# A recurrent scan step whose TensorE outputs are split into two halves in two PSUM banks

## The edit

TensorE forms a step's outputs in two passes over all eight feature chunks: half 0 (output chunks 0 to 3) into PSUM bank 0, half 1 (chunks 4 to 7) into bank 1, with 128 columns to a matmul and 64 matmuls to a step. The first pass starts on the first half of the state and waits for the second half at its fifth chunk. VectorE transposes each half with an instruction of its own and runs four scans, one for each half and batch row. The scans write straight into a history of 384 steps, `y_h`, from which the next step's weights, the decay product and the output projection read; GpSimd's copy is gone. The gate scale `ga`, until now multiplied into two copies of the output weights, is applied by GpSimd to the projection's result. A step without a unit has four spare matmuls in place of six, into other PSUM banks, and some such steps have none.

```diff
 KA = 4
 K0, KN = (0, KA), (KA, KC - KA)
...
     def yi(k, b):
-        return 8 * b + k
+        h = int(k >= KA)
+        return 2 * K0[h] + KN[h] * b + k - K0[h]
+
+    def yrow(k, b):
+        return (2 * yi(k, b) + 1) * RL
...
-    def hist_gpsimd(gp, t):
-        h0 = (t // 128 % 3) * YH + (t % 128) * 16
-        gp.wait_ge(s_y, 2 * (t + 1))
...
-        gp.tensor_scalar(y_fm[:, h0:h0 + 16], y_s[:, 32 * (t % 4) + 1:32 * (t % 4) + 32:2],
-                         1.0, None, op0=ALU.mult).then_inc(s_hist, 1)
...
     def att_gpsimd(gp, c, i):
+        gp.tensor_tensor(tp, tp, ga_rep[:, b * D + hh * 512:b * D + (hh + 1) * 512], op=ALU.mult)
         gp.wait_ge(s_xa, 2 * c + b + 1)
-        gp.tensor_tensor(xs, xs, tmpo[:, (i % 2) * 512:(i % 2 + 1) * 512], op=ALU.add).then_inc(s_wev, 1)
+        gp.drain()
+        gp.tensor_tensor(xs, xs, tp, op=ALU.add).then_inc(s_wev, 1)
...
+    def turn_vector(ve, t, h):
+        ve.wait_ge(s_mb if h else s_ma, t)
+        ve.transpose(s_tp[:, 16 + 32 * K0[h]:16 + 32 * (K0[h] + KN[h])],
+                     ps_sc[:, 512 * h:512 * h + 32 * KN[h]]).then_inc(s_tb if h else s_ta, 1)
+
+    def scan_vector(ve, t, h):
+        for b in range(NB):
+            m, n = 2 * K0[h] + KN[h] * b, KN[h]
+            y0 = 2 * m * RL + t % RL
+            sn = ve.tensor_tensor_scan(y_h[:, y0:y0 + (2 * n - 1) * RL + 1:RL],
+                                       s_tp[:, 32 * K0[h] + b:32 * K0[h] + b + 32 * n - 15:16],
+                                       s_cst[:, 2 * m:2 * (m + n)], 0.0, ALU.mult, ALU.add)
+            if b == NB - 1:
+                sn.then_inc(s_yb if h else s_ya, 1)
+
     def step_vector(ve, t):
-        ve.tensor_tensor(s_dec[:], y_s[:, prev:prev + 32], dec2[:], op=ALU.mult)
+        ve.tensor_tensor(s_dec[:, 1:32:2], y_h[:, y1:y1 + 30 * RL + 1:2 * RL], dec2[:], op=ALU.mult)
         ve.drain()
...
         ve.tensor_tensor(s_cst[:], s_dec[:], uv_st[:, uv:uv + 32], op=ALU.add)
-        if t >= 4:
-            ve.wait_ge(s_hist, t - 3)
-        ve.wait_ge(s_mm, t)
-        ve.transpose(s_tp[:, 16:272], ps_sc[:, o:o + 256])
-        ve.drain()
-        for g in range(2):
-            ve.tensor_tensor_scan(y_s[:, cur + 16 * g:cur + 16 * g + 16],
-                                  s_tp[:, g:g + 241:16], s_cst[:, 16 * g:16 * g + 16],
-                                  0.0, ALU.mult, ALU.add).then_inc(s_y, 1)
+        turn_vector(ve, t, 0)
+        turn_vector(ve, t, 1)
+        ve.wait_ge(s_ta, t)
+        scan_vector(ve, t, 0)
+        ve.wait_ge(s_tb, t)
+        scan_vector(ve, t, 1)
         ve.drain()
...
     def step_tensor(te, t):
-        for k in range(KC):
-            if k == 0:
-                te.wait_ge(s_y, 2 * t)
-            yk = prev + 2 * k + 1
-            for j in range(4):
-                mm = te.matmul(ps_sc[32 * j:32 * j + 2, o:o + 256], y_s[:, yk:yk + 17:16],
-                               wrT[:, k * D + 256 * j:k * D + 256 * (j + 1)],
-                               start=(k == 0), stop=(k == KC - 1), skip_group_check=True)
-                if k == KC - 1 and j == 3:
-                    mm.then_inc(s_mm, 1)
+        for h in range(2):
+            for k in range(KC):
+                if h == 0 and k == 0:
+                    te.wait_ge(s_ya, t)
+                if h == 0 and k == KA:
+                    te.wait_ge(s_yb, t)
+                yk, kb = yrow(k, 0) + (t - 1) % RL, 2 * RL * KN[int(k >= KA)]
+                for j in range(4):
+                    c0 = k * D + 256 * j + 32 * K0[h]
+                    mm = te.matmul(ps_sc[32 * j:32 * j + 2, 512 * h:512 * h + 32 * KN[h]],
+                                   y_h[:, yk:yk + kb + 1:kb], wrT[:, c0:c0 + 32 * KN[h]],
+                                   start=(k == 0), stop=(k == KC - 1), skip_group_check=True)
+                    if k == KC - 1 and j == 3:
+                        mm.then_inc(s_mb if h else s_ma, 1)
...
-    def spare_tensor(te, t):
-        o = 512 * ((t + 1) % 2) + 256
-        for i in range(6):
-            te.matmul(ps_sc[:, o:o + 256], wgT[:, i * 128:(i + 1) * 128], wrT[:, i * 256:(i + 1) * 256],
+    def spare_tensor(te, w, po):
+        if w < 2 or (w == 2 and po < 2) or 22 <= po < 66:
...
+            o = ps_p[:, 1536:1792]
...
+        else:
+            return
+        for i in range(4):
+            te.matmul(o, wgT[:, i * 128:(i + 1) * 128], wrT[:, i * 256:(i + 1) * 256],
                       start=True, stop=True, skip_group_check=True)
...
-            for k in range(KC):
-                ve.tensor_tensor(woT[:, (b * KC + k) * D:(b * KC + k + 1) * D], woF[:, k * D:(k + 1) * D],
-                                 ga_rep, op=ALU.mult)
```

More of the change, by code:

```diff
@@ L28 @@
 Q_AT = 8
+KA = 4
+K0, KN = (0, KA), (KA, KC - KA)
 def build_program():
@@ L60, in build_program @@
     wgT = A("wgT", [128, KC * D], BF16)
-    woT = A("woT", [128, NB * KC * D], BF16)
+    woT = A("woT", [128, KC * D], BF16)
+    ga_rep = A("ga_rep", [128, NB * D], F32)
     gb_rep = A("gb_rep", [128, NB * D], F32)
@@ L71, in build_program @@
     modc = A("modc", [128, 64], F32)
-    dec2 = A("dec2", [128, 32], F32)
+    dec2 = A("dec2", [128, 16], F32)
     id_b = A("id_b", [128, 128], BF16)
@@ L105, in build_program @@
     lnbb = gb_rep
-    ga_rep, lst_b, rowt = wmodf[:, 0:D], wmodf[:, D:D + 640], wmodf[0:2, 2 * D:4 * D]
+    lst_b, rowt = wmodf[:, D:D + 640], wmodf[0:2, 2 * D:4 * D]
     s_one, s_iota, s_id = S("s_one"), S("s_iota"), S("s_id")
@@ L213, in setup_vector @@
         ve.tensor_scalar(vecs[:, OM:OM + 8], vecs[:, DF:DF + 8], -1.0, 1.0, op0=ALU.mult, op1=ALU.add)
-        for bb in range(2):
-            ve.tensor_copy(dec2[:, 16 * bb + 1:16 * bb + 16:2], vecs[:, DF:DF + 8])
+        for h in range(2):
+            for b in range(NB):
+                d0 = 2 * K0[h] + KN[h] * b
+                ve.tensor_copy(dec2[:, d0:d0 + KN[h]], vecs[:, DF + K0[h]:DF + K0[h] + KN[h]])
         for k in range(KC):
@@ L246, in setup_vector @@
         for k in range(KC):
-            ve.tensor_tensor(woF[:, k * D:(k + 1) * D], woF[:, k * D:(k + 1) * D], ps_p[:, 0:1024],
+            ve.tensor_tensor(woT[:, k * D:(k + 1) * D], woF[:, k * D:(k + 1) * D], ps_p[:, 0:1024],
                              op=ALU.subtract)
@@ L252, in setup_vector @@
             ve.wait_ge(s_gar, b + 1)
-            ve.tensor_copy(ga_rep, ps_p[:, 0:1024])
+            ve.tensor_copy(ga_rep[:, br], ps_p[:, 0:1024])
             ve.tensor_copy(gb_rep[:, br], ps_p[:, 1024:2048])
             ve.drain().then_inc(s_gav, 1)
-            ve.tensor_tensor(bo_rep[:, br], ga_rep, bo_keep[:], op=ALU.mult)
+            ve.tensor_tensor(bo_rep[:, br], ga_rep[:, br], bo_keep[:], op=ALU.mult)
             ve.tensor_tensor(bp_rep[:, br], gb_rep[:, br], bp_keep[:], op=ALU.mult)
-            for k in range(KC):
-                ve.tensor_tensor(woT[:, (b * KC + k) * D:(b * KC + k + 1) * D], woF[:, k * D:(k + 1) * D],
-                                 ga_rep, op=ALU.mult)
             ve.drain()
@@ L380, in build_program @@
         c.__exit__(None, None, None)
-    UV, YH = 4096, 2048
+    UV, RL = 4096, 384
     uv_st = A("uv_st", [128, 2 * UV], BF16)
-    y_fm = A("y_fm", [128, 3 * YH], BF16)
-    y_s = A("y_s", [128, 4 * 32], BF16)
-    s_tp = A("s_tp", [128, 514], F32)
+    y_h = A("y_h", [128, 32 * RL], BF16)
+    s_tp = A("s_tp", [128, 272], F32)
     s_dec = A("s_dec", [128, 32], F32)
@@ L411, in build_program @@
     mxc = h3[:, 4096:4352].bitcast(F32)
-    s_y, s_mm, s_hist = S("s_y"), S("s_mm"), S("s_hist")
+    s_ya, s_yb, s_ma, s_mb = S("s_ya"), S("s_yb"), S("s_ma"), S("s_mb")
+    s_ta, s_tb = S("s_ta"), S("s_tb")
     s_gx, s_gs, s_gv, s_gd, s_gm, s_gn, s_gt, s_ge = (
@@ L434, in yi, with uv_slots @@
     def yi(k, b):
-        return 8 * b + k
+        h = int(k >= KA)
+        return 2 * K0[h] + KN[h] * b + k - K0[h]
+    def yrow(k, b):
+        return (2 * yi(k, b) + 1) * RL
+    def uv_slots(c, e, s):
+        i, n = 2 * yi(e, 0) + s, 2 * KN[int(e >= KA)]
+        uv3 = uv_st[:, (c % 2) * UV:(c % 2 + 1) * UV].rearrange("p (t x) -> p x t", x=32)
+        return uv3[:, i:i + n + 1:n, :]
     def granules(po):
@@ L552, in main_sync @@
         sy.wait_ge(s_out, 16 * 2 * NCH)
-    def hist_gpsimd(gp, t):
-        h0 = (t // 128 % 3) * YH + (t % 128) * 16
-        gp.wait_ge(s_y, 2 * (t + 1))
-        if t >= 384 and t % 128 == 0:
-            gp.wait_ge(s_wo, 2 * (t // 128 - 2))
-        gp.tensor_scalar(y_fm[:, h0:h0 + 16], y_s[:, 32 * (t % 4) + 1:32 * (t % 4) + 32:2],
-                         1.0, None, op0=ALU.mult).then_inc(s_hist, 1)
     def uv_gpsimd(gp, c, e):
         n = 8 * c + e
-        uv3 = uv_st[:, (c % 2) * UV:(c % 2 + 1) * UV].rearrange("p (t x) -> p x t", x=32)
-        cu = 2 * e
         gp.wait_ge(s_ge, 2 * c + 2)
@@ L571, in uv_gpsimd @@
         gp.wait_ge(s_u, n + 1)
-        gp.tensor_tensor(uv3[:, cu + 1:cu + 18:16, :], hmp[:].rearrange("p (b t) -> p b t", b=NB),
```

(93 more changed lines are left out.)

## The computation

```python
def step(h, inp):                      # x: (16, 2048, 1024), 2048 steps in order
    x_t, z_t = inp
    pred_x = h @ Wr.T + br             # 1024 x 1024, needs the whole h of the step before
    h_new = decay_factor * h + one_minus * (z_t * (x_t - pred_x))
    return (h_new, h_new)
_, ys = jax.lax.scan(step, h0, (x_t_first, z_t_first))
y = layernorm(moveaxis(ys, 0, 1)) * ln_w + ln_b
x = x + ga * (y @ Wo.T + bo)
x = x + gb * ffn(layernorm(x) * (1 + cb) + sb)     # 1024 -> 4096 -> 1024, fake-quantized, LoRA
```

## Baseline

| | |
|---|---|
| Time, median of 3 runs | 5190.98 us (5186.79 to 5195.63) |
| Span of the profiled execution, slowest core (core 7) | 5187.7 us (cores 5157.7 to 5187.7) |
| PE / DVE / ACT / POOL busy | 85% / 52% / 27% / 25% |
| Mean granted TensorE clock, core 7 | 0.976 |
| Chain that ended last, by engine | PE 61%, DVE 15%, issue 7%, DMA 4%, DVEq 3%, ACT 3% |
| The step's matmuls (L1008) | 65,504, mean 274 ns; 548.3 us idle before them, 481.9 of it released by the scan |
| Transpose (L740) | 2,047, mean 450 ns, first start 322.3, last start 4950.7 us |
| Scans (L743) | 4,094, mean 200 ns |
| History copy (L560, POOL) | 2,048, mean 258 ns |
| Spare matmuls (L1155) | 4,656, mean 275 ns |
| Scaling of the output weights before the first step (L259, DVE) | 16, mean 1221 ns |

### One profiled run, no edit

How to read it: one execution, slowest core, us unless ns; L and a number is a source line. 1 busy time by engine, 2 the same in 40 slices (tenths; PEclk the granted TensorE clock), 3 DMA queues, 4 the chain that set the end, 5 groups by cost and what they waited for, 6 DMA issues and landing times.

```text
span 5187.7 us, 202341 instructions; the slowest of 8 cores (5157.7 to 5187.7 us)
## 1 busy us (share of the span) xinstructions
PE 4414.0 (85%) x81180; PEld 2802.5 (54%) x81180; DVE 2708.3 (52%) x10871; ACT 1379.8 (27%) x2136; POOL 1277.4 (25%) x2672
## 2 busy tenths in 40 slices
PE   6758877888989898888989898888989898988976
PEld 1335554655555565655556565655555565656543
DVE  1457755555555555555455555555555555555510
ACT  1020356222222222222221322222222222322033
POOL 1121223213141313223141313222131413132112
PEclk9889999999999999999999999999999999999988
DMA  7224366130403122131303122221304032221244
GB/s 207 90 82 128 107 203 173 55 104 29 126 23 104 55 76 83 50 93 39 116 23 112 47 83 76 60 83 48 111 21 124 33 94 65 67 81 56 90 139 150
DMA packets 227346, 454.64 MB, mean 88 GB/s; under 512 B 55664, under 2 KB 56304, under 8 KB 223280
## 3 DMA queue, kind: packets, MB, share of 16 engines
q1 hardware_dynamic: 221312, 416.14, 26.3%
q0 software_dynamic: 5104, 25.55, 1.8%
HBM read 407.56 MB, written 33.55 MB: 85 GB/s over the span
## 4 chain that ended last, share of the span: by engine, by line
PE 61%; DVE 15%; issue 7%; DMA 4%; DVEq 3%; ACT 3%; POOLq 1%; ACTq 0%; POOL 0%; SPq 0%
PE ps_sc L1008 38%; PE ps_f L1108 9%; DVE s_tp L740 8%; PE ps_p L1131 8%; DVE y_s L743 5%; DMA xg<-x 2%; PE ps_p L1073 2%; DVEq L746 2%; PE ps_f L1034 2%; PE ps_f L1110 1%; PE ps_f L1076 1%; DVE s_dec L732 1%; ACT sfc L922 1%; DMA h<-W_fc 1%; DVEq L741 1%
## 5 line engine op out<-in xcount | busy, mean ns | idle before, releaser
L1008 PE MATMUL ps_sc<-wrT,y_s 128*2 128x256 bf16 x65504 | 2168.4, 274 | 548.3 <-DVE y_s L743 481.9
L1008 PEld LDWEIGHTS ps_sc<-wrT,y_s 128*2 128x2 bf16 x65504 | 1465.0, 84 | 1286.9 <-issue 1141.9
L740 DVE STREAM_TRANSPOSE s_tp<-ps_sc 128x256 f32<-128x256 f32 x2047 | 921.9, 450 | 1399.1 <-PE ps_sc L1008 1376.9
L560 POOL TENSOR_SCALAR y_fm<-y_s 128x16 bf16<-128x16 bf16 x2048 | 528.3, 258 | 3287.1 <-DVE y_s L743 3247.4
L743 DVE TENSOR_TENSOR_SCAN y_s<-s_tp,s_cst 128x16 bf16<-128x16 f32 x4094 | 648.9, 200 | 161.8 <-issue 13.2
L1155 PE MATMUL ps_sc<-wrT,wgT 128*128 128x256 bf16 x4656 | 644.9, 275 | 0.0
L1108 PE MATMUL ps_f<-actT,wring 128*128 128x256 bf16 x4096 | 535.3, 275 | 17.8 <-ACT sfc L922 16.4
L736 DVE TENSOR_TENSOR s_cst<-s_dec,uv_st 128x32 f32<-128x32 f32 x2047 | 450.5, 220 | 161.6 <-issue 10.6
L732 DVE TENSOR_TENSOR s_dec<-y_s,dec 128x32 f32<-128x32 bf16 x2047 | 437.8, 214 | 182.2 <-issue 9.7
L1131 PE MATMUL ps_p<-wring,h 128*128 128x512 bf16 x2048 | 528.2, 386 | 2.7 <-DMA wring<-wqpr_h 2.7
L1155 PEld LDWEIGHTS ps_sc<-wrT,wgT 128*128 128x128 bf16 x4656 | 392.6, 98 | 210.2 <-issue 173.7
(11 more groups left out here) (186 smaller groups left out, 2544.9 us busy)
## 6 DMA issues: line engine op xcount, KB each, us to landing
wring<-wqfc_h SPq DMA_DIRECT2D x512, 256.0 KB, 3.0
wring<-wqpr_h SPq DMA_DIRECT2D x512, 256.0 KB, 2.9
h<-W_fc SPq DMA_DIRECT2D x64, 512.0 KB, 4.0
h<-W_proj SPq DMA_DIRECT2D x64, 512.0 KB, 4.1
wmodf<-wmod POOLq DMA_DIRECT2D x24, 1024.0 KB, 7.2
xg<-x SPq DMA_DIRECT2D x32, 512.0 KB, 4.0
x<-x SPq DMA_DIRECT2D x32, 512.0 KB, 3.5
out<-x SPq DMA_DIRECT2D x32, 512.0 KB, 3.0
```

The lines of the kernel that those rows point to most:

```text
L560: gp.tensor_scalar(y_fm[:, h0:h0 + 16], y_s[:, 32 * (t % 4) + 1:32 * (t % 4) + 32:2], 1.0, None, op0=ALU.mult).then_inc(s_hist, 1)
L740: ve.transpose(s_tp[:, 16:272], ps_sc[:, o:o + 256])
L1008: mm = te.matmul(ps_sc[32 * j:32 * j + 2, o:o + 256], y_s[:, yk:yk + 17:16], wrT[:, k * D + 256 * j:k * D + 256 * (j + 1)], start=(k == 0) ...
```

## Timing with the edit

Slower: a run takes 16.9% more time than it did.

The change makes the kernel slower: 6,090.91 us (6,083.17 to 6,096.01, 4 runs) against 5,193.31 us before in the same call, ratio 1.1695, 95% interval 1.1628 to 1.1763. The forecast was 4,735 us.

What follows compares the result with a forecast made beforehand. The recurrence, one chain alternating between two engines over 2,047 steps of 2.26 us, was taken as the bound. Saving 0.22 us a step (450 us) and 16 setup scalings of 1.2 us gave 4,735 us, range 4,600 to 5,030.

Steps and rivals of the forecast that it cites:

- The sum: Whole kernel: 450 us gained over the recurrence, plus 16 weight scalings of 1.2 us leaving the setup, gives 4,735 us.
- The gain of 450 us: Recurrence: the total saving forecast over its 2,047 steps, at an average of 0.22 us each.
- the 19 us of setup: Setup before the first step: 16 weight scalings of 1.2 us each were to disappear.
- A bare step: Recurrence step without a projection unit: was to fall from 2.11 to about 1.85 us through less TensorE waiting.
- From the last transpose's start to the next matmul: End of a bare step, where TensorE waits: estimated at 0.64 us instead of 0.94.
- 16 rounds of four pairs: TensorE's step matmuls at 128 columns: last start at 0.86 us, where 8 rounds of 256 columns needed 0.77.
- What one burst shows can be kept up: TensorE issue: four load and matmul pairs inside 57 ns, presumed from eight loads and four matmuls within 60 ns.
- The other side: Rival on TensorE issue: sustained 25 ns a pair, 64 pairs in 1.6 us, kernel about 6,000 us; chance of slower 0.14.
- The average gain of 0.22 us over 2,047 steps: Recurrence: mean saving per step across all kinds of step, 450 us in total.
- Steps with four matmuls of the second FFN layer: Recurrence steps with a projection unit (four matmuls, 1.04 us): 1.85 to 1.9 us by TensorE's own work.
- Steps of the output projection: Eight heavier recurrence steps of each chunk: expected to gain little.
- The history copy gated nothing: GpSimd's copy in each step: its removal was taken to hold nothing back, with no size given.

## Review

### Why the prediction was wrong

The main cause: the change doubles the step's pairs of a weight load and a matmul from 32 to 64, and TensorE runs out of instructions. They come in pieces of 256 over a queue of their own, and when a piece is used up before the next has come, the engine stops, mostly in the middle of a step. Such gaps took 1,076 us in the kernel after (23 us before), which is more than the 898 us by which it is slower. On a core with complete records 863 of its 887 gaps end at the first instruction of a piece, as a shortage of instructions has it and no wait for data or for another engine would. With the doubled pairs alone, everything else as before, the kernel took 6,054 us, ratio 1.163 (1.1562 to 1.1698); the whole change had 1.1695 (1.1628 to 1.1763). With 48 pairs it took 5,329 us, ratio 1.0242. With the rest of the change and 32 pairs the gaps were back at 22 us.

Point by point:

- *The sum.* The gain of 450 us and the 19 us of setup, taken off 5,191, make 4,722; the forecast says 4,735. The forecast accounts for none of the 13 us between them, and the setup gave less than it had: the first step starts at 316.2 us, where it was 320.3, 4 us earlier and not 19.
- *A bare step falls from 2.11 to about 1.85 us.* Held: in the kernel after a step without a gap starts its matmuls at 2,814.98 us and the next at 2,816.80, which is 1.82 us. From the last transpose's start to the next matmul the forecast had 0.64 us; the trace has 0.62 (2,816.18 to 2,816.80).
- *16 rounds of four pairs put the last start 0.86 us after the first.* Held where there is no gap: 64 matmuls in 1.08 us, the last taking 0.22.
- *What one burst shows can be kept up.* This is the step that failed. The forecast took eight loads and four matmuls under way within 60 ns in the old kernel as enough to show that four pairs fit in 57 ns in every step. That burst shows how fast instructions that have arrived can start. It doesn't show how fast they arrive. The profile page before had the other number: 651 pieces in the span, one every 7.3 us in the recurrence. At a forecast 1.85 us with 128 loads and matmuls a step, a piece had to come every 3.7 us, twice as often, and nothing in the old trace showed that. With the doubled count the kernels needed 4.8 us a piece, whether the rest of the step was old (4.79) or new (4.84). In the kernel after, 256 instructions last 3.8 us without a gap, but from the first start out of one piece it takes about 2.2 us until the next transfer starts and 2.5 more until a gap ends (all medians). Outside the gaps the new rest was 138 us quicker over the whole recurrence (4,449 us against 4,587), and the gaps took that back: 1,076 us against 911.
- *The other side: 25 ns a pair, a step of about 2.5 us, some 6,000 us.* The time came out near that, by another mechanism. Whole steps run at 13.7 ns a pair ((1.08 - 0.22) us / 63); the mean step of 2.70 us is made of steps of 1.8 to 2.1 us and of steps that wait about a microsecond for instructions, so the near agreement is chance.
- *The average gain of 0.22 us over 2,047 steps.* Failed also without the gaps. Outside them the recurrence took 4,449 us, where it was 4,607: 0.08 us a step. Part of it is TensorE's own work, which the forecast had too small. Steps with four matmuls of the second FFN layer, forecast at 1.85 to 1.9 us, took 1.97 (2.12 before). The 448 steps with nine matmuls of the first FFN layer, which the forecast does not name, took 2.09 (2.12 before). Steps of the output projection, which were to gain little, went from 2.53 to 2.11. (These are medians of steps without a gap.) The other part is on VectorE, in the next point: with 32 pairs and all else of the change the commonest step was 2.00 us, but the kernel took 5,268 us, 1.2% more than before.
- *The history copy gated nothing.* It gated GpSimd's long instructions. The copy waited for each step's scans, so that what followed it started at a less harmful time. Without it, and with a multiplication more for each part of the projection's result, they met VectorE's scans and products and held them up: what they took beyond their usual time came to 328 us in the kernel after and 389 in the same kernel with 32 pairs, against 175 before. With the pacing back and the multiplication left out, the kernel with 32 pairs was held up for 184 us and took 5,055 us, ratio 0.9734 (0.9706 to 0.9762) to the kernel before. Which of the two brought more of that was not measured by itself.

The Trainium skill, "Runtime: NRT & Kernel Launch", section "Instruction fetch mechanics", states that an engine's instructions are refilled in blocks of 16 KiB, 256 instructions, by a DMA queue of its own, and that the cost of a block boundary is mostly hidden. The block size agrees with this trace (18.94 MB in 1,156 pieces). That it is hidden agrees with the kernel before (23 us over 636 pieces) and not with the kernel after (1,076 us over 1,141, or 0.94 us each); there the measurement decides.

### What to carry to other kernels

When a change cuts work into more and smaller instructions, count the instructions of that engine per microsecond as well as their durations, and compare with what the trace shows to have been sustained: bytes and pieces of the instruction queue, and the idle time put down to "issue". Here the next piece came too late at 14 of 635 pieces when 256 instructions lasted 6.9 us at the median, at 128 of 891 when they lasted 4.9, and at 863 of 1,141 when they lasted 3.8. A burst tells the pace of instructions that are already there. And before an instruction that seems to gate nothing is removed, look at what starts behind it on its engine, and whom that can hold up.

### What the runs showed of the hardware

- Instruction supply has a threshold rather than a price. In the old kernel a piece of 256 instructions was used up every 7.3 us and the gaps came to 23 us; with 48 pairs a step it was every 5.3 us and 147 us of gaps, with 64 pairs 4.8 us and 911 us. A gap ends about 2.5 us after a piece's transfer started. This also happens where no data moves: in ten microseconds of the kernel after with two gaps, two pieces for TensorE and one of another instruction queue were all the traffic.
- Four column groups together start pairs of a load and a 128-column matmul 13.7 ns apart, 55 ns within one group (64 pairs in 1.08 us, the last matmul taking 0.22).
- GpSimd's instructions of two 128x512 operands (1.26 to 1.28 us) held VectorE's scans and products up for as much as 1.1 us, those of two 128x1024 operands (2.1 us) for as much as 1.9, while none of the 4,094 transposes out of PSUM in the same kernel was held up by more than 0.25 us. The Trainium skill, "SBUF — State Buffer", section "Who interferes with whom", states that a VectorE instruction with two inputs in SBUF contends with a GpSimd instruction that reads SBUF, and that the order of issue decides which of them waits. The trace agrees: in the kernel with 32 pairs a VectorE product that started 0.23 us after a GpSimd addition, at 2,698.22 us, ended with it, at 2,699.3.
- The granted clock fell to half (1.2 of 2.4 GHz) after such pauses: where several such waits followed each other in the kernel with 32 pairs, TensorE was busy for 6.25 of 10 us at a mean clock of 0.68, and for 17.33 of 20 us at full clock shortly before. In all there were 246 us of half clock in the kernel before, 665 in the kernel with 32 pairs and the rest of the change, 482 with GpSimd paced again and its multiplication left out. Gaps for want of instructions did less: 338 us of half clock beside 911 us of gaps with the pairs doubled in the old kernel. The kernel after, which has both, had 737.
